# Layernorm roots on GpSimd in two instructions, and GpSimd's order made of single row transfers

## The diff under test

The root becomes two instructions on GpSimd, the power and one product; adding eps and the change of the mean's sign go to VectorE, behind the statistics. In the scheduler a set of six transfers becomes six entries of the list (`rest`), and a root that is ready goes ahead of the next of them. The scheduler's own costs change too: a root 0.9 where it was 1.5, ScalarE's start 0.3 behind it where it was 0.7, the last part of "stat" 0.45 where it was 0.3. Semaphore counts of the set-up follow from the memsets that are gone.

```diff
--- before.py
+++ after.py
@@ -766,7 +766,7 @@
     TT = 2 * NT
     group = {q: g for g, tiles in enumerate(groups) for q in tiles}
     alias = {group[q] for q in range(4, NT)}
-    COST = {"stat": (0.4, 0.45, 0.3), "choose": (0.4, 0.55), "table": (0.05,), "shift": (0.3,),
+    COST = {"stat": (0.4, 0.45, 0.45), "choose": (0.4, 0.55), "table": (0.05,), "shift": (0.3,),
             "rows": (0.45, 0.45, 0.45, 0.2), "lag": (0.55, 0.45, 0.45, 0.6, 0.4), "conv": (0.55,), "more": (0.55,)}
     FIRST, SPLITS = -10, NX + 2
     items, start, at_dve, at_act, at_pe, pool, order = [], {}, {}, {}, {}, [], []
...
@@ -963,16 +963,22 @@
         while pool_t <= t:
             if roots and roots[0][0] <= pool_t:
                 _, job = roots.pop(0)
-                pool.append(("root", *job[1:]))
-                pool_t += 1.5
-                norms.append((pool_t + 0.7, ("norm", *job[1:])))
+                pool.append(("root", *job[1:], 0))
+                pool_t += 0.9
+                norms.append((pool_t + 0.3, ("norm", *job[1:])))
+                continue
+            if rest:
+                what, q, b, k = rest.pop(0)
+                pool.append((what, q, b, k))
+                pool_t += 3.85 / TOPK
+                if not rest and what == "gather":
+                    waiting.append((pool_t + 1.7, q, b))
+                elif not rest and (q, b) == (groups[group[q]][-1], B - 1):
+                    landed[group[q]] = pool_t + 2
                 continue
             if units and units[0][0] <= pool_t:
-                _, what, q, b = units.pop(0)
-                pool.append((what, q, b))
-                pool_t += 3.85
-                if (q, b) == (groups[group[q]][-1], B - 1):
-                    landed[group[q]] = pool_t + 2
+                rest = [(*units[0][1:], k) for k in range(TOPK)]
+                units.pop(0)
                 continue
             ok = gathers and gathers[0][0] <= pool_t and all(landed.get(g, 1e9) <= pool_t for g in alias)
             if ok:
@@ -981,9 +987,7 @@
                 ok = j < 0 or pos.get(("rows", j // B, j % B), 1e9) < n
             if ok:
                 gathers.pop(0)
-                pool.append((what, q, b))
-                pool_t += 3.85
-                waiting.append((pool_t + 1.7, q, b))
+                rest = [(what, q, b, k) for k in range(TOPK)]
                 continue
             pool_t += 0.1
     return items, start, at_dve, at_act, at_pe, pool, {k[1:]: i for i, k in enumerate(order)}, pos, sums_at, FIRST, n + 6
...
@@ -1299,36 +1301,28 @@
 
         @block.gpsimd
         def _(pool):
-            pool.memset(eps[:], EPS).then_inc(s["made"], 1)
             pool.memset(neg_half[:], -0.5).then_inc(s["made"], 1)
             pool.memset(lg[:, :, :, NX:NX + 1].rearrange("p g b e -> p (g b e)"), NEVER[0]).then_inc(s["made"], 1)
             pool.memset(lg[:, :, :, NX + 1:].rearrange("p g b e -> p (g b e)"), NEVER[1]).then_inc(s["made"], 1)
             for i, lo in enumerate((0, 64)):
-                pool.wait_ge(s["made"], 4 + i)
+                pool.wait_ge(s["made"], 3 + i)
                 pool.memset(ysh[lo:lo + 16].rearrange("p a b e -> p (a b e)"), 0.0).then_inc(s["made"], 1)
-            pool.wait_ge(s["made"], 6)
+            pool.wait_ge(s["made"], 5)
             pool.memset(warm[:], 0.0).then_inc(s["made"], 1)
             pool.memset(cnt[:], 0.0).then_inc(s["made"], 1)
             pool.iota(block_no[:], [[0, 1]], base=0, channel_multiplier=1, allow_small_or_imprecise_dtypes=True).then_inc(s["made"], 1)
             pool.memset(tri, 1.0).then_inc(s["made"], 1)
-            pool.wait_ge(s["made"], 10)
+            pool.wait_ge(s["made"], 9)
             pool.affine_select(out=tri, in_=tri, compare_op=ALU.is_gt, fill=0.0, base=0, pattern=[[1, P]],
                                channel_multiplier=-1).then_inc(s["made"], 1)
-            pool.memset(zero[:], 0.0).then_inc(s["zero"], 1)
-            pool.wait_ge(s["zero"], 1)
-            pool.wait_ge(s["const"], 16)
 
             def root(which, q):
                 k = ROOT[which, q]
                 pool.wait_ge(s["stat"], k + 1)
-                r, minus = rstd[:, k % 4], bias[:, k % 4]
-                pool.tensor_tensor(r, mv[:, k % 4, :, 1], eps[:], ALU.add).then_inc(s["eps"], 1)
-                pool.tensor_tensor(minus, zero[:], mv[:, k % 4, :, 0], ALU.subtract).then_inc(s["minus"], 1)
-                pool.wait_ge(s["eps"], 2 * k + 1)
-                pool.tensor_tensor(r, r, neg_half[:], ALU.pow).then_inc(s["eps"], 1)
-                pool.wait_ge(s["eps"], 2 * k + 2)
-                pool.wait_ge(s["minus"], k + 1)
-                pool.tensor_tensor(minus, minus, r, ALU.mult).then_inc(s["root"], 1)
+                r = rstd[:, k % 4]
+                pool.tensor_tensor(r, mv[:, k % 4, :, 1], neg_half[:], ALU.pow).then_inc(s["pow"], 1)
+                pool.wait_ge(s["pow"], k + 1)
+                pool.tensor_tensor(bias[:, k % 4], mv[:, k % 4, :, 0], r, ALU.mult).then_inc(s["root"], 1)
 
             flown = []
 
@@ -1338,40 +1332,38 @@
                     pool.wait_ge(*flown[-3])
                 flown.append((signal, value))
 
-            def scatter(q, b):
+            def scatter(q, b, k):
                 g = GROUP[q]
-                if b == 0 and q == GROUPS[g][0]:
+                if k == b == 0 and q == GROUPS[g][0]:
                     pool.wait_ge(s["idx"], g + 1)
                     if g >= 3:
                         pool.wait_ge(s["xd"], RIX[LAST[g - 3]] + 1)
-                for k in range(TOPK):
-                    three_in_flight(s_sc[g][k % 3], 16 * (TOPK // 3 * local(q, b) + k // 3 + 1))
-                    at = idx[:, g % 3, local(q, b), k:k + 1]
-                    pool.indirect_dma_start(xs[g % 3][0:NBK[g] * P, :], bass.IndirectOffsetOnAxis(at, 0), xn(q)[:, b, :],
-                                            None).then_inc(s_sc[g][k % 3], 16)
-
-            def gather(q, b):
+                three_in_flight(s_sc[g][k % 3], 16 * (TOPK // 3 * local(q, b) + k // 3 + 1))
+                at = idx[:, g % 3, local(q, b), k:k + 1]
+                pool.indirect_dma_start(xs[g % 3][0:NBK[g] * P, :], bass.IndirectOffsetOnAxis(at, 0), xn(q)[:, b, :],
+                                        None).then_inc(s_sc[g][k % 3], 16)
+
+            def gather(q, b, k):
                 g, j = GROUP[q], B * q + b
-                if b == 0 and q == GROUPS[g][0]:
+                if k == b == 0 and q == GROUPS[g][0]:
                     stored(pool, LAST[g])
                     if g == 0:
                         for i in (1, 2):
                             scattered(pool, i)
-                if j >= 4:
+                if j >= 4 and k == 0:
                     pool.wait_ge(s["sum1"], j - 3)
-                for k in range(TOPK):
-                    three_in_flight(s_rows[j % 4][k % 3], 16 * (TOPK // 3 * (j // 4) + k // 3 + 1))
-                    at = idx[:, g % 3, local(q, b), k:k + 1]
-                    pool.indirect_dma_start(rowset(q, b)[:, k, :], None, ys[g % 3][0:NBK[g] * P, :],
-                                            bass.IndirectOffsetOnAxis(at, 0)).then_inc(s_rows[j % 4][k % 3], 16)
-
-            for what, i, j in POOL:
+                three_in_flight(s_rows[j % 4][k % 3], 16 * (TOPK // 3 * (j // 4) + k // 3 + 1))
+                at = idx[:, g % 3, local(q, b), k:k + 1]
+                pool.indirect_dma_start(rowset(q, b)[:, k, :], None, ys[g % 3][0:NBK[g] * P, :],
+                                        bass.IndirectOffsetOnAxis(at, 0)).then_inc(s_rows[j % 4][k % 3], 16)
+
+            for what, i, j, k in POOL:
                 if what == "root":
                     root(i, j)
                 elif what == "scatter":
-                    scatter(i, j)
+                    scatter(i, j, k)
                 else:
-                    gather(i, j)
+                    gather(i, j, k)
 
         @block.scalar
         def _(act):
...
@@ -1544,7 +1536,9 @@
                 else:
                     for b in range(B):
                         last = dve.bn_aggr(mv[:, k % 4, b], stats[:, k % 4, b])
-                    last.then_inc(s["stat"], 1)
+                    link(last)
+                    dve.tensor_scalar(mv[:, k % 4, :, 1], mv[:, k % 4, :, 1], EPS, None, ALU.add)
+                    dve.tensor_scalar(mv[:, k % 4, :, 0], mv[:, k % 4, :, 0], -1.0, None, ALU.mult).then_inc(s["stat"], 1)
 
             def product(n):
                 dve.wait_ge(s["g"], n + 1)
```

More of the change, by code:

```diff
@@ L776, in ffn_schedule @@
     close_at, shared_at, last_r = {}, {}, {}
-    soon, norms = [], []
+    soon, norms, rest = [], [], []
     late = [("S", q, 0, 0) for q in put_off]
@@ L954, in ffn_schedule @@
                     sums_at[q] = n
-            if not (left or late or soon or norms or jobs or roots or units or gathers or waiting or running) and len(start) == TT \
```

(11 more changed lines are left out.)

## What the kernel has to compute

```python
def _layernorm(x, axis=-1, eps=1e-05):
    m = jnp.mean(x, axis=axis, keepdims=True)
    v = jnp.var(x, axis=axis, keepdims=True)
    return (x - m) / jnp.sqrt(v + eps)

def _L0_ffn_ref(x, gate_w, w1, w2, shared_w1, shared_w2):   # TOP_K = 6 of E = 16 experts
    ...
    shared_out = _silu_and_mul(xf @ shared_w1.T) @ shared_w2.T
    logits = xf @ gate_w.T
    probs = jax.nn.softmax(logits.astype(jnp.float32), axis=-1)
    routing_weights, selected = jax.lax.top_k(probs, TOP_K)
    combine = jnp.zeros((T, E), jnp.float32).at[jnp.arange(T)[:, None], selected].add(routing_weights).astype(x.dtype)
    gate_up = jnp.einsum('th,eoh->teo', xf, w1)
    act = _silu_and_mul(gate_up)
    moe_out = jnp.einsum('te,tei,ehi->th', combine, act, w2)
    return (moe_out + shared_out).reshape(B, S, Hd)

x = L0_attn_a_x                                             # 4 x 1024 x 256, float32
x = x + _L0_attn_a_ref(_layernorm(x, axis=-1), ...)
x = x + _L0_ffn_ref(_layernorm(x, axis=-1), ...)
x = x + _L0_attn_b_ref(_layernorm(x, axis=-1), ...)         # convolution over the position, silu
x = x + _L0_ffn_ref(_layernorm(x, axis=-1), ...)
```

## Where the time went without the edit

| | before |
|---|---|
| time, median of 3 runs | 2105.03 us (2101.87 to 2110.35) |
| time of the profiled execution | 2105.06 us |
| its span | 2103.2 us |
| TensorE busy | 1874.7 us (89%) |
| VectorE busy | 1453.5 us (69%) |
| ScalarE busy | 1180.9 us (56%) |
| GpSimd busy | 1117.4 us (53%) |

### One profiled run, no edit

One profiled execution on the slowest core, in us unless ns is written; L12 is line 12 of the kernel. 1 busy time (PEld: TensorE's weight loads), 2 busy tenths in 40 slices (PEclk: granted clock), 3 DMA queues, 4 the chain that ended last, 5 costly groups with the idle time before them and its releaser, 6 DMA issues. The chain is left out here.

```text
span 2103.2 us, 41493 instructions
## 1 busy us (share of the span) xinstructions
PE 1874.7 (89%) x10922; PEld 1308.2 (62%) x10922; DVE 1453.5 (69%) x3682; ACT 1180.9 (56%) x3164; POOL 1117.4 (53%) x1284
## 2 busy tenths in 40 slices
PE   5887999899975899999999999996999199999996
PEld 4434444444523677777777777775777177777775
DVE  4767788688784676555687687764877077868766
ACT  3565676576673665555566556553555055555553
POOL 1434455355593377666620463577636655656645
PEclk9797999899887799999999999998999599999998
DMA  3296796666433766777865786545867278788843
GB/s 112 39 220 143 211 224 127 212 138 111 91 50 94 232 193 191 238 227 220 217 163 143 205 220 190 165 157 166 215 173 227 108 188 232 223 226 243 218 122 106
DMA packets 458006, 367.08 MB, mean 175 GB/s; under 512 B 302144, under 2 KB 422528, under 8 KB 457088
## 3 DMA queue, kind: packets, MB, share of 16 engines
q1 hardware_dynamic: 420160, 262.15, 47.4%
q0 software_dynamic: 36864, 100.71, 15.3%
q10 hardware_dynamic: 768, 1.57, 0.5%
HBM read 215.11 MB, written 185.99 MB: 191 GB/s over the span
## 5 line engine op out<-in xcount | busy, mean ns | idle before, releaser
L1804 PE MATMUL ffn_psum<-w,xt 128*128 (+1 forms) x2152 | 737.8, 466 | 33.4 <-DVE xt L1572 19.8
L1833 PE MATMUL ffn_psum<-wd,ah 128*128 (+1 forms) x1806 | 524.0, 359 | 11.4 <-DVE al L1577 10.8
L1365 POOL DMA_INDIRECT rows<-ys,idx x384 | 379.0, 987 | 281.4 <-DMA rows<-ys,idx 100.7
L1804 PEld LDWEIGHTS ffn_psum<-w,xt 128*128 128x128 f32 x2152 | 369.5, 192 | 163.2 <-issue 48.5
L1833 PEld LDWEIGHTS ffn_psum<-wd,ah 128*128 128x128 f32 x1806 | 335.5, 191 | 124.7 <-issue 14.7
L471 DVE TENSOR_TENSOR a<-a 128x1024 f32<-128x1024 f32 (+2 forms) x304 | 328.5, 1106 | 95.4 <-ACT a L367 95.2
L1390 ACT ACTIVATE sg<-ffn_psum 128x176 f32<-128x176 f32 x602 | 189.9, 315 | 341.6 <-PE ffn_psum L1804 340.8
L1562 DVE TENSOR_TENSOR ac<-sg,ffn_psum 128x176 f32<-128x176 f32 x602 | 202.0, 336 | 258.5 <-ACT sg L1390 183.8
L1350 POOL DMA_INDIRECT xs<-xn,idx x288 | 286.8, 996 | 175.7 <-issue 75.2
L367 ACT ACTIVATE a<-attn_psum 128x1024 f32<-128x1024 f32 (+1 forms) x320 | 290.4, 942 | 132.2 <-PE attn_psum L691 131.8
L1833 PE MATMUL ffn_psum<-wd,al 128*128 (+1 forms) x1204 | 313.2, 282 | 0.0
(11 more groups left out here) (191 smaller groups left out, 2136.0 us busy)
## 6 DMA issues: line engine op xcount, KB each, us to landing
ys<-yo SPq DMA_DIRECT2D x474, 128.0 KB
xin<-xs SPq DMA_DIRECT2D x936, 64.0 KB
acc<-x SPq DMA_DIRECT2D x24, 512.0 KB, 4.8
qt<-by_head SPq DMA_DIRECT2D x42, 256.0 KB, 8.3
kt<-by_head SPq DMA_DIRECT2D x42, 256.0 KB, 8.7
xs<-x SPq DMA_DIRECT2D x3, 2944.0 KB, 20.7
by_head<-sq SPq DMA_DIRECT2D x14, 512.0 KB, 6.6
by_head<-cs SPq DMA_DIRECT2D x14, 512.0 KB, 7.8
```

The costliest lines, as they stand in the source:

```text
L1365: pool.indirect_dma_start(rowset(q, b)[:, k, :], None, ys[g % 3][0:NBK[g] * P, :], bass.IndirectOffsetOnAxis(at, 0)).then_inc(s_rows[j % 4 ...
L1804: last = pe.matmul(GU(n)[:, 0:wide], x[:, k * P:(k + 1) * P], of(k), start=k == 0, stop=k == KE - 1)
L1833: last = pe.matmul(Y(m), a[:, part * P:part * P + P], of(i), start=opens and j == 0, stop=closes(n) and j == len(terms) - 1, skip_group_ch ...
```

## On the chip

Change in run time: -1.1%.

The kernel after took 2080.6 us (median of 4 runs, 2076.97 to 2083.64), the kernel before, with a fourth run, 2103.68 us (2101.87 to 2110.35). The ratio is 0.9889, with a 95% interval of 0.987 to 0.9908: 1.1% faster, 23 us.

What follows compares the result with a forecast made beforehand. TensorE was taken to bound the kernel except at the passage between layers, where it waits for GpSimd's scatter. 8 us off that stop plus 2 us at 1400 us made 10 us: 2095 us, between 2070 and 2117 us.

Steps and rivals of the forecast that it cites:

- TensorE bounds the kernel, except for 46.5 us and 17 us, because a scatter isn't done: Between first and second layer: TensorE idles 46.5 us awaiting GpSimd's scattered rows, and 17 us in the stretch from 1400 us.
- The instructions that go save little, 0.6 us per root, and that is hidden: Roots on GpSimd: 0.6 us less for each of 24, 14 us in all, nearly all hidden behind TensorE.
- A root waits 3.2 us less for its place, 4 us in all, and two of them bring a tile's scatter 8 us forward: GpSimd's list: single transfers cut a root's average wait; with 0.6 us, about 4 us per root, two roots per tile.
- 8 us off the 46.5 us stop: TensorE's stop between the layers: second-layer scatter starts some 8 us sooner, counted once against the 46.5 us.
- 2 us for the idle stretch at 1400 us: TensorE's idle time in the stretch from 1400 us: 2 us less, added to the 8 us.
- New costs lay out the list anew, and the stop gets longer by a set or two, 2118 us: Scheduler's lists: later scatters or gathers lengthen the stop by 7.7 us per set, about 2118 us; chance of slower 0.22.

Runs made afterwards that it cites:

- the five other kernels: Against the kernel before: new instructions with old lists 1.0005; earlier choice of experts 0.9993; four roots later 0.9995; both edits 0.9927; kernel after with old costs 0.9955.

## Review

### Why the prediction had the direction right and the size and the cause wrong

The prediction was 10 us faster, 2095 us, in a range of 2070 to 2117 us. The kernel became 23 us faster (2103.68 to 2080.6 us, ratio 0.9889, 0.987 to 0.9908).

**The main cause.** The gain comes from three cost numbers in the scheduler that lays out the program (the root of a layernorm on GpSimd 0.9 for 1.5 blocks, the norm on ScalarE 0.3 for 0.7 behind it, the last part of the statistics 0.45 for 0.3), and neither from the shorter root nor from single transfers. With these three numbers changed and nothing else the kernel took 2070.4 us where the kernel before took 2100.9 us beside it, ratio 0.9864 (0.9825 to 0.9903). With the new instructions and the old lists it stayed at 1.0005 (0.9978 to 1.0031). With the change complete but sets of six kept whole it was at 0.9862 (0.9818 to 0.9905). Single transfers do give something where the costs stay old, 0.9955 (0.9929 to 0.9982), but nothing measurable on top of the new costs.

**How the lists gain.** TensorE has two long stops, each of which ends when GpSimd has scattered a group of rows. In the kernel before they lasted 15.2 and 46.2 us. With the full change the scatter of the first of these groups starts 17 us sooner and ends 13 us sooner, counted from the start of the mixture layers, and the first stop is gone. The scatter of the second group ends 20.6 us sooner and TensorE reaches that stop 12.8 us sooner, so it lasts 38.6 us, 7.6 us less. In the profiled executions the time from the start of the mixture layers (at 675.8 and 679.4 us) to the end of the second stop is 1007.4 us before and 987.0 us after, 20.4 us less. From there to the end it is 420.1 and 408.7 us, 11.4 us less; with the attention 3.7 us longer in the profile after, that makes the 28 us between the two spans. Of the 11.4 us, 6.0 us is work: 42 matmuls of four gate blocks (they compute a tile's expert logits) stand ahead of the second stop's end in the new list. The other 5.4 us is less idle time, 24.9 for 30.3 us; the five other kernels with the 42 matmuls behind the stop had 24.2 to 28.6 us of it, so no cause is shown for that part.

**Why a scatter ends sooner.** In the old lists two things hold it back, and both have to go. The choice of experts stands behind other work in VectorE's list, so the scatter starts late; and roots stand so early in GpSimd's list that a scatter that starts sooner waits for their statistics. Put by hand into the old lists, the earlier choice alone gave 0.9993: the first scatter started 9.1 us sooner, waited 15.0 us for statistics (1.6 us before) and ended 0.8 us sooner. The later roots alone gave 0.9995, both together 0.9927 (0.9902 to 0.9952), with stops of 8.8 and 38.7 us. That is 0.7% of the 1.1%. In the kernel after, the first scatter still waits 8.8 us for statistics, more than before; what carries there is its start, 17 us sooner, which is 11 us more than with the two edits by hand. This part was not separated from the four gate blocks, which the two edits by hand do not move; nor were the three costs tried one at a time.

**Step by step.**

- "TensorE bounds the kernel, except for 46.5 us and 17 us, because a scatter isn't done." Right, but for a detail: the long stop is 46.2 us, and 46.5 us was the sum of two waits. Most of the gain was found there, 20.4 us of it up to the end of the long stop.
- "The instructions that go save little, 0.6 us per root, and that is hidden." Right in kind: 1.0005 with the new instructions alone. The size was too large: from the first to the last instruction a root takes 1.33 us where it took 1.70 us, 0.4 us less.
- "A root waits 3.2 us less for its place, 4 us in all, and two of them bring a tile's scatter 8 us forward." This step failed. Roots stood 1.3 us less behind their statistics on average (55.2 us over 24 roots before, 23.8 us after; so 2.3 us each before, where the prediction took 3.8 us), and single transfers did not hold the wait under 1.3 us either: three roots still stood 4.8, 5.0 and 5.8 us behind their statistics, as the list is fixed when the program is built. And the time won isn't passed on: ScalarE waited for a root once, 1.3 us, in the whole kernel before, because the norm has a fixed place in its list. The row that says so was there to be read before. With sets whole the roots waited 44.0 us, and the kernel was as fast. With the earlier choice and the later roots put in by hand they waited 64.8 us, longer than before, and the kernel was 0.7% faster.
- "8 us off the 46.5 us stop." It measured 7.6 us, but not for that reason, so the nearness of the two numbers is luck: with the sets whole, so that roots stood behind sets of six as before, this stop was 39.7 us, 6.5 us shorter too.
- "2 us for the idle stretch at 1400 us." This is the term of the wrong size: the stop there was 15.2 us, and all of it went. TensorE's work in that stretch rose from 33.3 to 48.5 us of 50 us. The stretch behind the second stop, 11.4 us shorter, had no term in the sum.
- "New costs lay out the list anew, and the stop gets longer by a set or two, 2118 us." The new layout was named as the strongest danger; it was the gain, with the other sign. One arrangement in this family did lengthen the second stop: single transfers with the old costs made it 51.0 us, and even that kernel was at 0.9955, as its first stop was gone.

### What to carry to other kernels

Where every engine replays a fixed list, ask before pricing an operation that is made shorter or moved ahead on one engine who waited for it: here ScalarE had waited for a root once, for 1.3 us, and the shorter root alone was worth nothing (1.0005). A scheduler's cost is part of the program: change the costs alone, and the instructions alone, as two separate kernels before crediting either. And an in-order queue that mixes long streams of transfers with small operations that wait for another engine can be late in two ways, at its start and at each of those operations; here mending either alone showed nothing (0.9993 and 0.9995), and mending both 0.9927.

### What the runs showed of the hardware

- A stop costs TensorE more than its length. The stretch of 50 us with the first stop had a mean granted clock of 0.83, between the two levels of 1.2 and 2.4 GHz; without the stop it had 1.00. In the kernel before, the clock fell to the lower level during the stop, when TensorE did nothing, and stayed there for the first 4.4 us of work (length, TensorE's busy time with its matmuls, granted clock):

```profile
1426.40:1441.50 15.10, 0.00 (x0) 0.58 0.41 129
1441.55:1446.00 4.45, 4.45 (x14) 0.51 0.54 149
1446.00:1450.00 4.00, 4.00 (x32) 1.00 0.66 181
```

  From these rows the slow start costs an estimated 2.2 us, half of 4.45 us. Over the whole way from the start of the mixture layers to the end of the second stop, and behind it, TensorE's rows before and after are:

```profile
675.75:1683.15 1007.40, 915.00 (x5028) 0.95 0.66 192
1683.15:2103.25 420.10, 389.83 (x2118) 0.98 0.69 195
...
679.41:1666.41 987.00, 915.13 (x5070) 0.97 0.67 197
1666.41:2075.16 408.75, 383.83 (x2076) 0.97 0.71 199
```

  So 42 more matmuls cost no more busy time ahead of the end of the second stop. It is a few us in a sum that lay between 912.8 and 917.5 us in the five other kernels with 5028 matmuls there, and a few records can be missing from a trace, so the size is rough.
- Taking the sum with eps and the sign over to VectorE cost it 0.17 and 0.16 us for four numbers per partition, against 0.22 and 0.20 us on GpSimd; the power, 1.05 us, did not change.
